# A recurrent cell's update gate: its sigmoid rows kept in the PSUM bank of its sums instead of SBUF

**Profile.** One profiled execution on the slowest core, in us unless ns is written; L12 is line 12 of the kernel. 1 busy time (PEld: TensorE's weight loads), 2 busy tenths in 40 slices (PEclk: granted clock), 3 DMA queues, 4 the chain that ended last, 5 costly groups with the idle time before them and its releaser, 6 DMA issues.

```text
span 495.4 us, 33340 instructions
## 1 busy us (share of the span) xinstructions
PE 476.8 (96%) x14670; PEld 370.4 (75%) x14670; DVE 386.7 (78%) x1709; ACT 211.8 (43%) x1004; POOL 100.5 (20%) x521
## 2 busy tenths in 40 slices
PE   8999999999999999999999999999999999999897
PEld 7666767777777777787677877777777777777676
DVE  1566678777889779887888779888798778887775
ACT  1333344444444444544445444454445444454341
POOL 1122222221222222222222222222222222222100
PEclk9999999999999999999999999999999999999999
DMA  4122230000000000000100000000000000000000
GB/s 139 47 89 69 79 79 4 5 5 15 15 5 6 11 20 13 5 4 15 27 5 5 4 26 15 5 4 15 26 4 7 4 16 15 5 4 16 15 0 23
DMA packets 8259, 10.68 MB, mean 22 GB/s; under 512 B 1329, under 2 KB 6705, under 8 KB 8114
## 3 DMA queue, kind: packets, MB, share of 16 engines
q1 hardware_dynamic: 8114, 8.55, 5.7%
HBM read 7.50 MB, written 1.05 MB: 17 GB/s over the span
## 4 chain that ended last, share of the span: by engine, by line
PE 85%; DVE 12%; issue 2%; POOL 0%; ACT 0%; POOLq 0%; DVEq 0%
PE ps_r L745 19%; PE ps_z L745 11%; PE ps_hn L740 10%; PE ps_gu L815 8%; PE ps_moe L838 8%; PE ps_gu L811 7%; PE ps_r L723 6%; PE ps_gu L895 5%; PE ps_gi L769 4%; DVE ps_hn L523 2%; DVE ps_hn L508 2%; DVE ps_r L505 2%; DVE ps_r L518 2%; DVE hid L534 2%; PE ps_t L829 2%
## 5 line engine op out<-in xcount | busy, mean ns | idle before, releaser
L415 ACT ACTIVATE cand_mul<-ps_r 128x8 f32<-128x8 f32 x256 | 47.4, 185 | 196.5 <-DVE ps_r L505 195.7
L376 POOL TENSOR_TENSOR hist<-hid,ones 128x8 f32<-128x8 f32 x256 | 53.5, 209 | 365.9 <-DVE hid L534 365.9
L505 DVE STREAM_TRANSPOSE ps_r<-ps_r 128x64 f32<-128x64 f32 x256 | 67.6, 264 | 74.5 <-PE ps_r L745 72.7
L745 PE MATMUL ps_r<-w_hh,hid 128*8 128x64 f32 x4096 | 106.5, 221 | 11.3 <-DVE hid L534 10.0
L745 PE MATMUL ps_z<-w_hh,hid 128*32 128x64 f32 x4096 | 110.9, 224 | 0.2 <-issue 0.2
L740 PE MATMUL ps_hn<-w_hh,hid 128*4 128x64 f32 x4096 | 104.2, 219 | 0.4 <-ACT ps_hn L401 0.4
L745 PEld LDWEIGHTS ps_r<-w_hh,hid 128*8 128x8 f32 x4096 | 60.9, 94 | 52.4 <-DVE hid L534 37.1
L745 PEld LDWEIGHTS ps_z<-w_hh,hid 128*32 128x32 f32 x4096 | 88.7, 142 | 0.7 <-issue 0.5
L740 PEld LDWEIGHTS ps_hn<-w_hh,hid 128*4 128x4 f32 x4096 | 68.8, 87 | 1.5 <-ACT ps_hn L401 0.6
L508 DVE STREAM_TRANSPOSE ps_hn<-ps_hn 128x64 f32<-128x64 f32 x256 | 68.0, 265 | 0.7 <-PE ps_hn L740 0.5
L523 DVE STREAM_TRANSPOSE ps_hn<-z_rows 128x64 f32<-128x64 f32 x256 | 66.5, 260 | 1.3 <-ACT z_rows L418 1.2
(11 more groups left out here) (117 smaller groups left out, 438.3 us busy)
## 6 DMA issues: line engine op xcount, KB each, us to landing
gate_up<-in_gu SPq DMA_DIRECT2D x8, 256.0 KB, 2.8
x_pre<-in_x_c SPq DMA_DIRECT2D x8, 128.0 KB, 2.0
down<-in_dn SPq DMA_DIRECT2D x8, 128.0 KB, 2.3
x_res<-in_x_c SPq DMA_DIRECT2D x8, 128.0 KB, 2.2
out_c<-out_sb SPq DMA_DIRECT2D x8, 128.0 KB, 1.8
w_hh<-in_w_hh SPq DMA_DIRECT2D x1, 768.0 KB, 6.6
w_ih<-in_w_ih SPq DMA_DIRECT2D x1, 512.0 KB, 4.1
w_ih<-in_w_ih SPq DMA_DIRECT2D x1, 256.0 KB, 4.1
```

Source lines behind the costliest of these rows:

```text
L505: nc.vector.transpose(turned_r[:, :], ps_r[:, 0:BLOCK]).then_inc(r_turned, 1)
L745: last = nc.tensor.matmul(gate_round(ps, quad, steps), hid_in_round(s, k, steps), gate_cols(w_hh, k, gate, quad), start=False, stop=True, ...
```

**Timings so far.**

- time, median of 3 runs: 494.43 us (493.69 to 494.7)
- profiled execution, its time and its span: 497.11 us, 495.4 us
- busy: PE, DVE, ACT: 476.8, 386.7, 211.8 us
- TensorE clock granted: full throughout
- steps of the cell: 256; L418 starts at 14.2 us the first time and at 467.7 us the last
- transpose, PSUM to PSUM (L508): 265 ns
- transpose of z rows, SBUF to PSUM (L523): 260 ns
- sigmoid or tanh of 8 columns, PSUM to SBUF (L415, L421): 185 ns
- idle of DVE put down to L418: 1.2 us, 4 times
- idle of the weight load of L723 put down to L523; to L418: 26.5 us, 90 times; 5.3 us, 16 times
- L534 starts at 251.41 us, the DVE operation after it, that doesn't need it, at: 251.54 us

**Reference program.**

```python
def cell(h, x):
    gi = x @ W_ih + b_ih
    gh = h @ W_hh + b_hh
    i_r, i_z, i_n = jnp.split(gi, 3, axis=-1)
    h_r, h_z, h_n = jnp.split(gh, 3, axis=-1)
    r = jax.nn.sigmoid(i_r + h_r)
    z = jax.nn.sigmoid(i_z + h_z)
    n = jnp.tanh(i_n + r * h_n)
    h_new = (1.0 - z) * n + z * h
    return (h_new, h_new)
...
x = x + _L0_ffn_ref(_L0_cond_ref(cond_2048, x, ...), ...)
x = x + _L1_ffn_ref(_L1_cond_ref(x, cond_2048[:, None, :], ...), ...)
```

**Patch.**

`z_rows` is no longer a tile in SBUF but columns 64 to 127 of the PSUM bank `ps_z`, whose columns 0 to 63 hold the sums. The sigmoid now reads and writes that bank, and the transpose reads it. The seeding of the bank, which opens a round, now waits on `upd_parts` (two per step: the transpose of the z rows and the tanh) instead of on the sigmoid of z.

```diff
-        z_rows = sb("z_rows", [P, BLOCK])
...
         turned_r = ps_r[:, BLOCK:2 * BLOCK]
+        z_rows = ps_z[:, BLOCK:2 * BLOCK]
...
             def input_z(q, rnd):
 
-                last = input_round(q, rnd, 1, ps_z, z_rows_ready, ROUND, 1)
+                last = input_round(q, rnd, 1, ps_z, upd_parts, ROUND, 2)
                 if rnd == ROUNDS - 1:
                     last.then_inc(gi_used, 1)
```

**Predicted.** The prediction took the state-to-state chain, run 256 times, as the bound. A gain of 3.0 us less 0.9 us for late seeding gave -2.1 us, so 492.3 us, range 490.0 to 495.3.

**After the run.** New time over old: 0.9955, so close to no change.

The changed kernel takes 493.27 us (median of 11 runs, 491.80 to 493.89), the kernel before 494.70 us in the same rounds (11 runs, 493.69 to 497.30). The ratio of the paired runs is 0.9955, with a 95% interval of 0.9939 to 0.9971: 0.45% faster, which is 494.7 x 0.0045 = 2.2 us (1.4 to 3.0).

The account below looks back on a forecast made before the run.

Parts of the forecast that it names:

- the sigmoid sets the transpose's start: At each step's end, the z sigmoid, not the scan ahead on VectorE, sets when its transpose starts, 0.20 us after the scan.
- The size of the sigmoid's saving: ScalarE's sigmoid of z, writing PSUM instead of SBUF, should take 205 ns in place of 224, about 19 ns less.
- The transpose's 5 ns: VectorE's transpose of the z rows, with its source in PSUM, should take 265 ns in place of 260.
- the tanh leaves room: At the step's end, the tanh branch allows the update to start 25 to 30 ns earlier; 14 ns was needed.
- The gain per step: The update starts 14 ns earlier, counted in 215 steps: 3.0 us saved.
- a sixth of the steps: Steps in which TensorE's filler work ends no earlier than the state is there, so the 14 ns gain is lost.
- The price of the late seeding: Seeding z at a round's end waits for the transpose; perhaps 0.03 us reaches the next step, 31 times: 0.9 us.
- the feared 1.9 us: In the slower case (497.6 us; slower by over 0.2%: chance 0.16), late seeding costs its whole 0.06 us 31 times.

**Why the prediction was right, and which of its terms were off.**

The prediction was 492.3 us, 2.1 us below the time before, with a range of 490.0 to 495.3. Measured were 493.27 us against 494.70 us before in the same rounds, and 2.2 us (1.4 to 3.0) by the paired ratio. The direction, the size and the mechanism held. Two of its terms were too large, one on each side, and they cancelled in part; that the total came within 0.1 us of the forecast is luck to that extent.

**The main cause.** ScalarE's sigmoid of the z sums is shorter when it writes PSUM: 208 ns against 224 ns into SBUF. It stands on the path that ends each of the 256 steps. With this destination alone, and the transpose still reading SBUF, the kernel was 2.4 us faster (1.2 to 3.6). With the sigmoid left in SBUF and the two other parts of the change made, the transpose's source and the seeding's wait, it was 1.5 us slower (0.2 to 2.7). The seeding's new wait alone made no measurable difference (ratio 1.001, 0.9991 to 1.0029). The two kernels that separate sigmoid and transpose leave the update gate's value out of the new state: their transpose reads a constant under the same wait.

**That the sigmoid sets the transpose's start: right.** This was read from a gap of 0.20 us between the scan and the transpose, where VectorE could start an independent operation after 0.13 us, and against an idle column that put only 1.2 us down to the sigmoid. Widening the sigmoid from 64 to 96 columns made it 26 ns longer and the kernel 7.1 us slower (5.1 to 9.1), where 26 ns x 256 is 6.7 us. In the changed kernel the transpose starts 14 ns earlier behind the scan (199.9 to 185.7 ns on average).

**The size of the sigmoid's saving: nearly right.** It was put together from three durations: an SBUF source costs 23 ns for 8 columns, a copy from SBUF to PSUM takes 228 ns for 64 columns, and so a PSUM destination should save 19 ns. It saves 16 ns, and 3 ns x 215 steps is 0.6 us of the gain that was forecast and did not come. The Trainium skill says the same in kind in "ScalarE: Activation LUTs", section "Step-by-step: what each stage is for": where one can choose an activation's destination, PSUM is the port with the lower latency. This trace agrees, 208 against 224 ns.

**The transpose's 5 ns: right.** It took 265 ns with its source in PSUM, and 260 ns with its source in SBUF. Off the sigmoid's 16 ns that leaves 11 ns, and the update starts 10 ns earlier on average (495.1 to 485.4 ns behind the scan). The prediction took the 5 ns off a saving of 19 and had 14. In "VectorE: DVE Perf Modes", section "Specifications", the Trainium skill places VectorE closer to SBUF and ScalarE closer to PSUM. This trace agrees: moving the same tile to PSUM shortened ScalarE's operation and lengthened VectorE's.

**That the tanh leaves room: right.** The update could come 14 ns earlier, the prediction said, because the tanh allowed 25 to 30. In the kernel after, the update starts 34 ns after the end of the transpose, as before (35 ns), and 55 ns after the end of the tanh (medians).

**The gain per step: mis-sized.** The prediction had 14 ns x 215 steps = 3.0 us, with the gain lost in a sixth of the steps. The update came 9.7 ns earlier, 9.7 x 256 = 2.5 us, and 2.2 ns x 255 = 0.6 us of it went back between the update and the next step's first transpose (751.6 ns on average before, 753.8 after). That leaves 1.9 us. A fifth of the gain was lost in this way, about the sixth that was assumed; the 14 ns were the part that was too large. In the median step all of the 11 ns arrive (1.767 to 1.756 us), and with the sigmoid's destination alone all of the 16 (1.751 us). So the loss is in single steps, and in part where the prediction put it, in steps in which filler work on TensorE is still under way as the state comes: about a third of it is in four of the 32 steps of a chunk (6, 12, 18 and 24, counted from 0). The timeline of such a step in the kernel after (a step 6):

```profile
250.38 0.27 PE L829 MATMUL ps_t<-ident,hidden 128*128 128x128 f32 x1
...
250.49 0.39 PE L769 MATMUL ps_gi<-w_ih,x_pre 128*128 128x128 f32 x2
250.51 0.21 DVE L534 TENSOR_TENSOR_SCAN hid<-ps_hn,hid 128x24 f32<-128x24 f32 x1
...
250.80 0.23 PEld L745 LDWEIGHTS ps_r<-w_hh,hid 128*8 128x8 f32 x16
250.81 0.41 PE L745 MATMUL ps_r<-w_hh,hid 128*8 128x64 f32 x16
```

The state's first weight load starts 0.29 us after the update, where most steps have 0.26, and the fillers' matmuls run until 250.88 by their modelled ends. In the same step before, it was 0.27 us. The update came earlier, TensorE was still busy, and what this step had gained was lost there. The earlier the update, the more steps are like this one: the distance was over 0.275 us in 6 steps with a sigmoid 26 ns longer, in 16 in the kernel before, in 27 in the changed kernel and in 33 with the sigmoid to PSUM alone, which brought the update 13.5 ns earlier; in the last two kernels most of them are steps 6, 12, 18 and 24 of a chunk. That the sigmoid to PSUM alone gained 2.4 us and not 16 ns x 256 = 4.1 us is explained by this in part; the rest was not tried apart.

**The price of the late seeding: mis-sized.** The prediction gave 0.03 us in each of 31 rounds, 0.9 us. With the new wait alone, in the kernel that keeps its rows in SBUF, the time was 495.88 us against 495.44 us, a ratio of 1.001 (0.9991 to 1.0029), and the mean step at a round's end, steps over 1.88 us left out, was 1.807 us against 1.808 us. By the trace it costs close to nothing: the seeds of r waited for the same transpose already, and z's seeds, ahead of them, started 68 ns later against the update (median over the 31 rounds) and still let the next step's first weight load start 0.26 us after it. The interval can't tell 0 from 0.9 us; the feared 1.9 us it excludes. So the smaller gain and the smaller cost met near the predicted sum: about 1.9 us less at most a few tenths by the means above, 2.2 us (1.4 to 3.0) measured, 2.1 predicted.

**The wait itself** is part of the price of the place. The Trainium skill, in "PSUM — Partial Sum Buffer", section "PSUM bank collisions raise a hardware error", asks that accesses of different engines to one bank and the same 32 partitions be ordered even if their bytes don't overlap. No run here shows it, since TensorE's seeding and VectorE's transpose of that bank were kept in order in every kernel.

**What to carry to other kernels.**

Where a small tile passes from ScalarE to VectorE on a sequential path, its place is worth a look: here the move from SBUF to PSUM took 16 ns off the one and put 5 ns on the other, which is only worth having because it came 256 times on the path. To find out whether such an operation has slack, look at the distance between starts and not at the idle column: an operation that waits under the record of the one before shows no idle time. And before a gain per step is multiplied by the number of steps, count the steps in which another engine's filler work ends just as the signal comes.

**What the runs showed of the hardware that was not expected.**

TensorE now and then stands still in the midst of its issue, with no wait that the profile shows. In the kernel after (timeline, TensorE and those that wait for it):

```profile
37.31 0.21 DVE L518 TENSOR_TENSOR_SCAN ps_r<-cand_mul,ps_hn 128x24 f32<-128x24 f32 x1
37.72 0.22 PEld L745 LDWEIGHTS ps_z<-w_hh,hid 128*32 128x32 f32 x8 [0.79 <-issue]
...
38.14 0.21 ACT L418 ACTIVATE ps_z<-ps_z 128x64 f32<-128x64 f32 x1 [0.87 <-PE ps_z L745]
...
38.38 0.27 DVE L523 STREAM_TRANSPOSE ps_hn<-ps_z 128x64 f32<-128x64 f32 x1 [0.86 <-ACT ps_z L418]
```

Halfway through the z products of one step the weight loads stop for 0.79 us, and the whole step becomes 0.88 us longer. The six to eleven longest steps of each profile (over 1.88 us, where 1.77 is usual) together hold 1.5 to 2.3 us above the usual step. They are not all of one kind. Three places come back in most profiles (the 21st, 24th and 140th step, 1.88 to 1.97 us), and in them no two weight loads start more than 0.22 us apart, so TensorE does not stand still there. Of the thirteen steps over 2 us in the six profiles, ten have a stop of 0.29 to 0.93 us between the starts of two weight loads, mostly at other steps in each profile. The cause of these stops stays open. The long steps and the varying start of the first step are as large as the effect under study, so one profiled span could not have shown it, while the mean distances within a step showed differences of 10 ns.
